# Buffers and store order of the x W stage, and one stage of the general path on PE as a loop

### What is the reference?

```python
xw = x @ W                         # 6250 x 128
ew = edge_attr @ edge_w            # 206250 x 128
msg = xw[src] * ew                 # gather of rows of xw by the edge's source
out = segment_sum(msg, dst) + b
x = layernorm(x + out)
# then SAGE, a normalized GCN layer, and a gated GCN layer with batch norm
```

### What was edited?

The copies of the seven turns go to seven places, which cover the gather buffer and, for turns 4 to 6, the message buffer and the window masks behind it. ACT no longer waits for a store. DVE waits for the seven stores' first three semaphores ahead of its first write there. On SP, the store of each turn stands ahead of the loads of edge weights, edge attributes, destinations and the window table, which are put between or behind the stores. On PE, the seven turns of the second stage of the general path, unrolled before, are a loop on the engine.

```diff
-        xwS = gath
+        xwS = BIG[:, 0:NT * T8 * D * 2].bitcast(F32).rearrange("p (t f) -> p t f", f=D)
+        assert NT * T8 * D == NG * T8 * D + 2 * T8 * D + 2 * T8 * WIN
...
-            sp.dma_start(dst_i, dst_d).then_inc(s_in["edges"], 16)
-            sp.dma_start(win_tab[:, :], half_d).then_inc(s_in["edges"], 16)
-            sp.wait_ge(s_const, 1)
-            for t in range(T8):
-                sp.dma_start(edge_w[ED * t:ED * t + ED, t, :], w_d[7, 0:ED, :]).then_inc(s_in["edge_w"], 16)
-            for n in range(NG):
-                sp.dma_start(ea[:, n, :], ea_d[n]).then_inc(s_ea[n], 16)
-
             for t in range(NT):
                 sp.wait_ge(s_rowev, 2 * t + 2)
                 sp.dma_start(xw_d[t * BT * P:(t + 1) * BT * P, :].rearrange("(b p) f -> p b f", p=P),
-                             xwS[:, T8 * (t % 4):T8 * (t % 4) + BT, :]).then_inc(s_rowst[t % 4], 16)
-                if t == NT - 2:
-                    sp.wait_ge(s_first, 2)
-                    sp.dma_start(first_d.rearrange("(p b) o -> p (b o)", b=NPB), run_edge[:, :]).then_inc(s_run, 16)
+                             xwS[:, T8 * t:T8 * t + BT, :]).then_inc(s_rowst[t % 4], 16)
+                if t == 0:
+                    sp.wait_ge(s_const, 1)
+                if 1 <= t <= 4:
+                    for k in (2 * t - 2, 2 * t - 1):
+                        sp.dma_start(edge_w[ED * k:ED * k + ED, k, :], w_d[7, 0:ED, :]).then_inc(s_in["edge_w"], 16)
+                    sp.dma_start(ea[:, t - 1, :], ea_d[t - 1]).then_inc(s_ea[t - 1], 16)
+            sp.dma_start(dst_i, dst_d).then_inc(s_in["edges"], 16)
+            sp.dma_start(win_tab[:, :], half_d).then_inc(s_in["edges"], 16)
+            sp.wait_ge(s_first, 2)
+            sp.dma_start(first_d.rearrange("(p b) o -> p (b o)", b=NPB), run_edge[:, :]).then_inc(s_run, 16)
             sp.wait_ge(s_run, 16)
...
             v.wait_ge(s_tab, 4)
+            for h in range(3):
+                v.wait_ge(s_rowst[h], 16 * ((NT + 3 - h) // 4))
...
-                for t in range(NT):
-                    pe.wait_ge(s_redo["act"], 2 + 2 * t)
+                with pe.Fori(0, NT) as t:
+                    pe.wait_ge(s_redo["act"], t * 2 + 2)
...
-                    pe.wait_ge(s_redo["dve"], REDO_ROWS + 5 * t + 2)
+                    pe.wait_ge(s_redo["dve"], t * 5 + (REDO_ROWS + 2))
...
             for t in range(NT):
                 for q, nb in ((0, 4), (1, BT - 4)):
                     act.wait_ge(s_rowxw, 2 * t + q + 1)
-                    if t >= 4 and q == 0:
-
-                        act.wait_ge(s_rowst[t % 4], 16 * (t // 4))
-                    nc.scalar.copy(xwS[:, T8 * (t % 4) + 4 * q:T8 * (t % 4) + 4 * q + nb, :], ...
+                    nc.scalar.copy(xwS[:, T8 * t + 4 * q:T8 * t + 4 * q + nb, :], ...
```

More of the change, by code:

```diff
@@ L1612, in _ @@
                     act.wait_ge(s_rowxw, 2 * t + q + 1)
-                    if t >= 4 and q == 0:
-                        act.wait_ge(s_rowst[t % 4], 16 * (t // 4))
-                    nc.scalar.copy(xwS[:, T8 * (t % 4) + 4 * q:T8 * (t % 4) + 4 * q + nb, :], PB[:, 2 * (t % 2) + q, 0:nb * P].rearrange("p (b n) -> p b n", n=P)).then_inc(s_rowev, 1)
+                    nc.scalar.copy(xwS[:, T8 * t + 4 * q:T8 * t + 4 * q + nb, :], PB[:, 2 * (t % 2) + q, 0:nb * P].rearrange("p (b n) -> p b n", n=P)).then_inc(s_rowev, 1)
             for h in range(4):
```

### Where does the old version spend its time?

How to read it: one execution, slowest core, us unless ns; L and a number is a source line. 1 busy time by engine, 2 the same in 40 slices (tenths; PEclk the granted TensorE clock), 3 DMA queues, 4 the chain that set the end, 5 groups by cost and what they waited for, 6 DMA issues and landing times.

```text
span 3281.0 us, 35389 instructions
## 1 busy us (share of the span) xinstructions
PE 2329.4 (71%) x13074; PEld 1470.9 (45%) x13074; DVE 1559.2 (48%) x2581; ACT 497.8 (15%) x798; POOL 1641.0 (50%) x1757
## 2 busy tenths in 40 slices
PE   3566556666667676667666677666666989999996
PEld 2344434444444444444443454444444544455553
DVE  2555554555555554555555555555554531222125
ACT  1011111111111111111111111111111221111113
POOL 5566656656666665666566666666665110002211
PEclk6565656666766666677676777867777999999998
DMA  6233333323333343434344344444445988876661
GB/s 203 57 85 83 85 87 87 105 80 96 105 93 104 101 123 94 119 94 117 111 132 110 105 124 120 135 117 130 130 127 116 245 299 308 289 271 245 249 242 40
DMA packets 456700, 456.22 MB, mean 139 GB/s; under 512 B 163573, under 2 KB 402250, under 8 KB 456522
## 3 DMA queue, kind: packets, MB, share of 16 engines
q1 hardware_dynamic: 237358, 281.24, 25.7%
q0 software_dynamic: 52832, 109.16, 12.8%
q10 hardware_dynamic: 166332, 63.48, 8.0%
HBM read 368.61 MB, written 85.13 MB: 138 GB/s over the span
## 4 chain that ended last, share of the span: by engine, by line
another core or an unknown queue 45%; PE 35%; ACT 7%; issue 6%; DVE 2%; DMA 2%; POOL 1%; ACTq 0%; SPq 0%; DVEq 0%; POOLq 0%
PE pb L1504 8%; PE pb L1505 8%; ACT tmp L1631 7%; PE pb L1373 5%; PE pb L1400 4%; PE pb L1363 3%; PE pb L1321 2%; PE pb L1379 2%; PE pb L1432 2%; POOL big L721 1%; PE pb L1522 1%; DMA big<-at 1%; DMA tmp<-at 0%; ACTq L1637 0%
## 5 line engine op out<-in xcount | busy, mean ns | idle before, releaser
L721 POOL DMA_INDIRECT big<-xw,big x1612 | 1527.3, 947 | 962.3 <-issue 577.0
L905 DVE TENSOR_TENSOR big<-pb,big 128x512 f32<-128x512 f32 x404 | 260.0, 685 | 1053.9 <-remote 723.9
L1373 PE MATMUL pb<-big 128*128 128x98 f16 x3136 | 271.1, 246 | 664.3 <-ACT tmp L1631 580.0
L1400 PEld LDWEIGHTS pb<-big 128*128 128x128 f32 x3232 | 550.5, 261 | 340.9 <-issue 319.0
L1400 PE MATMUL pb<-big 128*128 128x64 f32 x3232 | 590.1, 349 | 117.8 <-issue 113.2
L1631 ACT CAST tmp<-pb 128x784 f16<-128x784 f32 x392 | 318.3, 812 | 2036.3 <-remote 1602.2
L1373 PEld LDWEIGHTS pb<-big 128*128 128x128 f16 x3136 | 230.0, 123 | 746.4 <-issue 412.4
L831 DVE TENSOR_TENSOR big<-pb,big 128x2048 f16<-128x2048 f32 x196 | 447.7, 2284 | 0.8
L1321 PE MATMUL pb<-big 64*128 64x512 f32 x808 | 318.3, 874 | 96.9 <-DVE big L905 82.0
L833 DVE TENSOR_TENSOR big<-pb,big 128x1568 f16<-128x1568 f32 x196 | 349.0, 1781 | 0.0
L1379 PE MATMUL pb<-tmp,ident 128*128 128x392 f16 x784 | 241.4, 450 | 0.0
(11 more groups left out here) (230 smaller groups left out, 1592.2 us busy)
## 6 DMA issues: line engine op xcount, KB each, us to landing
at<-tmp SPq DMA_DIRECT2D x196, 392.0 KB
big<-at SPq DMA_DIRECT2D x24, 3200.0 KB, 10.9
big<-at SPq DMA_DIRECT2D x24, 3072.0 KB, 19.7
big<-at ACTq DMA_DIRECT2D x32, 896.0 KB
big<-xw,big POOLq DMA_INDIRECT x1612
big<-in_ea SPq DMA_DIRECT2D x202, 64.0 KB
big<-at SPq DMA_DIRECT2D x13, 896.0 KB
big<-at ACTq DMA_DIRECT2D x24, 336.0 KB
```

The lines of the kernel that those rows point to most:

```text
L721: nc.gpsimd.indirect_dma_start(gath[:, T8 * (n % NG) + t % T8, :], None, xw_d, bass.IndirectOffsetOnAxis(ap=src_i[:, t:t + 1], axis=0)).th ...
L905: nc.vector.tensor_tensor(msg[:, T8 * (n % 2) + 4 * q:T8 * (n % 2) + 4 * q + 4, :], PB[:, q, :].rearrange("p (t f) -> p t f", f=D), gath[: ...
L1373: last = nc.tensor.matmul(PB[:, 4 + g, i * KW:i * KW + KW], hot_lo[:, at_pair, :], hot_key[:, at_pair, :], start=True, stop=True)
L1400: last = nc.tensor.matmul(PB[:, 2 + n % 2, 0:WIN], msg[:, T8 * (n % 2) + t, :], hot_win[:, T8 * (n % 2) + t, :], start=(t == 0), stop=(t = ...
```

### What were the times without the change?

| what | value |
|---|---|
| time, median of 3 (lowest, highest) | 3289.78 us (3287.21, 3290.77) |
| the profiled execution's own time | 3282.78 us |
| its span | 3281.0 us |
| PE busy | 2329.4 us (71%) |
| POOL busy | 1641.0 us (50%) |
| DVE busy | 1559.2 us (48%) |
| ACT busy | 497.8 us (15%) |
| POOL L721, the gathers, busy | 1527.3 us, x1612, 947 ns each |
| mean granted clock of PE | 0.752 |

### What happened to the run time?

The edit hardly moved the run time (+0.34%).

| | before | after |
|---|---|---|
| median of 34 runs | 3290.27 us | 3302.44 us |
| lowest, highest | 3271.80, 3304.12 us | 3287.04, 3311.62 us |
| profiled execution, span | 3281.0 us | 3296.1 us |
| PE busy, mean granted clock | 2329.4 us, 0.752 | 2319.1 us, 0.754 |
| POOL busy | 1641.0 us | 1642.1 us |

The ratio of after to before is 1.0034, with a 95% interval of 1.0022 to 1.0045: 0.0034 x 3290.3 = 11.2 us slower. The time is in waits, and so the start is read first.

What follows compares the result with a forecast made beforehand. The first 32 us were taken as bound by gathers waiting for the last of seven stores, the loop as keeping one pace whatever PE's clock. Sum: 3289.8 - 5.9 (earlier start) - 1.0 (PE's branch) = 3283 us, range 3273 to 3294.

Steps and rivals of the forecast that it cites:

- POOL itself needs none of them: Loads moved behind the stores: the destinations, now loaded last, are needed by DVE only after its table work, not by POOL.
- The first term, 6.4 us earlier at the first gather: Kernel start: without ACT's wait for a store, first gather at about 26.1 instead of 32.48; 5.9 us counted.
- the last store goes out at 21.6: Kernel start: PE ends at 20.9, ACT's last copy and the issue follow within about 0.7 us; before, 27.96.
- 0.5 us for full DMA engines: Kernel start: DMA engines are full in this stretch, so the 6.4 us gain is cut to 5.9 us.
- An early start carries to the end in full: POOL's gather loop: one pace, 1.54 and 1.53 us per gather, whatever PE's clock, so the 5.9 us reach its end.
- The branch on PE, 1 us: PE's jump over the general path: shorter code gives back 1 us of 6.87 us idle, a guess.
- The strongest way to a slower kernel: Gather loop: moved loads and load of x meet first gathers; 0.1 us more in 202 steps, 20 us, 3303 us.

### Why was the prediction wrong?

It gave 3283 us, a range of 3273 to 3294, and a gain as likeliest; measured were 3302.44 us, 0.34% more than before. In short: a wait came in that was not in the prediction's sum, and the gain in it did not arrive even at the first gather.

**The main cause, a wait of 8.8 us for a small table.** The ninth operation of POOL's loop reads a table of first edges (3200 numbers) that SP stores to DRAM and loads back. The change put the store of that table behind the loads of destinations and window table, so the load back was issued at 33.86 instead of 30.86 us. Three microseconds are little, but within them the load of x (6250 x 128 x 4 bytes = 3.2 MB) was issued on ACT's queue, at 31.32 (31.68 before). The small load, before ahead of it and landed in 3.9 us, now took 17.6 us, and POOL, which needed it at 43.5, had it at 52.3. The kernel became 11.2 us slower (interval 1.0022 to 1.0045). With the whole change in place and only the load of x held until the table had landed, the load took 3.8 us, POOL had no wait, and the ratio was 0.9999 (0.9983 to 1.0015). With the load of the table and that of the next destinations exchanged in SP's order in the kernel before, and nothing else, POOL waited 9.5 us and the ratio was 1.0021 (1.0004 to 1.0039).

**The step that failed.** The prediction said that the destinations, now loaded last, are needed by DVE only late, "and POOL itself needs none of them". True of the destinations, but the question was what stands behind them in SP's queue. The store and the load of the first edges do, POOL needs those, and neither was in the sum. The trace of before had both, at 26.11 and 30.86 us, and the operation that uses them at 42.5 us: 7.7 us of room after a landing at 34.8. That room was not looked for.

**The first term, 6.4 us earlier at the first gather.** It was 0.4 us (32.12 for 32.48). The part on PE and ACT was right: without the wait for a store ACT's last copy ended at 19.96 us, even before the predicted time. The step that failed is "the last store goes out at 21.6": it took only ACT's end and not SP's issuing in between. SP spent 1.5 to 3.5 us on each pair of edge-weight loads between two stores, and the last store went out at about 26.4. With these loads behind the stores the first gather started at 28.06. The prediction had taken off 0.5 us for full DMA engines; the trace of the kernel after has their share at 1.09 from 16 to 20 us and at 0.76 from 20 to 26 us, so in the second stretch they were not what held the stores.

**An early start carries to the end in full.** The prediction took this from POOL's pace, 1.54 us for each gather early and 1.53 late. But in both kernels POOL starts a gather every 1.25 us when it does not wait, so the 1.54 hold waits for others: in the kernel before 259.4 us for PE, in 51 waits. In such a wait a lead can be lost whole. With the whole change in place and POOL's use of the table moved one group later, POOL was 8.0 us ahead of the kernel before at its eighth group and level with it at the ninth, after 23.1 us of waiting for PE. When the first gather started 3.6 us earlier still, DVE's product for the sixth group of edges came 1.0 us earlier. What such a start is worth in the time of the whole kernel was not measured.

A delay, on the other hand, did go through. DVE's product for the sixth group was 11.5 us late and the last group of gathers 11.6. It was not a plain shift: at the seventh group the kernel after was only 1.0 us behind, because the kernel before had by then waited 9.1 us for DVE; the kernel after then waited 10.1 us for DVE one group later. Why the one is passed on and the other not, these runs do not show.

**The branch on PE, 1 us.** The prediction guessed that shorter code behind the branch that PE jumps over would give back 1 us of the 6.87 us idle there. It came out as nothing: 6.95 us with the loop on PE alone. Over all traces the gap is 6.86 to 6.89 us without the loop and 6.58 to 6.95 us with it, so this cut of the skipped code changes it by no more than 0.3 us. The Trainium skill, page "Runtime: NRT & Kernel Launch", section "Instruction fetch mechanics", says that a jump outside the instructions at hand must fetch them first; a gap that nearly stays while the skipped code shrinks would fit, but no run here shows a fetch as its cause.

**The strongest way to a slower kernel** that the prediction named had the right time of the meeting, the moved loads and the load of x with the first gathers, and the wrong effect: 0.1 us more in each of 202 steps, 3303 us. The time is near that by chance. From the ninth group of gathers to the last both kernels took 2385.9 us, where 0.1 us in each step would have added 19 us, more than the 14 us by which this stretch moved over all eight traces; what was new was one wait ahead of that stretch.

What stays open: with POOL's use of the table moved one group later the wait was gone and DVE's product for the sixth group came at 125.2 us (125.1 before), yet the ratio was 1.0022 (1.0006 to 1.0037). It is not settled whether some microseconds of the 11.2 come from elsewhere; 0.9999 with the load of x held back speaks against it.

### What carries over to other kernels?

When a group of transfers moves ahead in an engine's issue order, everything behind it moves back: list what else that queue issues, who uses it, and how much room it had between landing and use, however small the transfer is. A small load that feeds an address table is best issued ahead of the large loads, those on other queues too: here 3 us of issue time cost 14 us of landing. A freed wait is worth what the next limit allows: when ACT was freed, the issue of the stores by SP was next and kept nearly all of the gain. And an even mean pace of one engine does not say that this engine sets the loop's pace: see first how much of it is waiting.

### What did the runs show of the hardware?

**A short load behind a long one on another queue.** 12.5 KB landed 3.9 us after issue when issued 0.8 us ahead of the load of x, and 17.6 us when issued 2.5 us behind it; 20.2 us behind 808 KB on its own queue, with the load of x 0.9 us after. With the load of x held back it took 3.8 us. With the edge loads behind all stores, the store of the same 12.5 KB was issued 3.8 us behind the load of x and 1.0 us behind 808 KB on its own queue, and the load that waits for it went out 14.3 us later; in the kernel before, with the load of x issued behind both, it was 4.7 us.

**SP is held while it issues.** Eight edge-weight loads of 8 KB took SP 3.65 us in a row at 11.3 us in the kernel before, 0.46 us each, and 8.4 us in four pairs between stores in the kernel after. The load of the next destinations took SP 2.11 us to issue before and 14.52 after.

**Three engines waited for PE long after its matmuls.** In the kernel after, PE's last matmul ahead of a pause is recorded to 91.35 us, and what waits for PE's semaphores starts 31 us later, on three engines within 0.06 us. From the timelines of PE, SP, ACT and DVE:

```profile
90.72 0.63 PE L1332 MATMUL pb<-ident,tmp 128*128 128x128 f32 x2
...
122.42 0.33 SPq L613 DMA_DIRECT2D big<-in_ea  x1
...
122.47 0.37 ACT L1652 CAST big<-pb 128x256 f16<-128x256 f32 x1 [91.18 <-remote]
...
122.48 1.29 DVE L907 TENSOR_TENSOR big<-pb,big 128x512 f32<-128x512 f32 x2 [34.58 <-issue]
```

POOL had issued its last gather at 113.55, with pauses of no more than 0.31 us since 53.5. In the kernel before PE's matmuls are recorded to 66.8 us, POOL's gathers run to 94.7 and the waiting engines start at 101.7. In both the release comes 7 to 8 us after POOL stops, with the load of x held back 3 us after. With POOL's use of the table moved one group later it was otherwise: matmuls recorded to 73.4 us, DVE at 97.07 and ACT at 104.01, while POOL issued on without a pause until 110.5. So a stop of POOL is not needed for the release. Whether POOL's stream holds back PE's completions, or PE is late for another reason and POOL merely runs into its own limit first, these runs do not tell. At 31 us against 11.2 it may matter more for this loop than the change does.
